# Graph network kernel: other places for the spline buffers, another order of SiLU, first spline turn and weight halves

### Which function is being tuned?

```python
h = relu(layernorm(x))                      # 1250 x 512
s, t = (h @ W) @ a[:512], (h @ W) @ a[512:]
e = leaky_relu(s[row] + t[col]); att = softmax of e over the edges of each row
agg = segment_sum(att * h[col], row)
x = x + silu(agg) @ base_w.T + einsum('nip,oip->no', b_splines(agg), spline_w)   # 8 bases
h = relu(layernorm(x))
for l in range(3): h = relu(batchnorm(normalised_adjacency @ (h @ W[l].T) + b[l]))
return x + h
```

### What was edited?

`kx`, the work buffer of the splines, moves from column Z4 (where `hH` lies) to Z4 + 3400, and `kh`, `km` and `ks1` go below it; the buffers of the later stages that lie on them swap in the same way. ScalarE's first SiLU stands right behind the last high half of the attention weights, ahead of the copies of group 3's sums; the first spline turn up to its squares stands ahead of the copies of group 4, and its value is finished before the second turn is begun, on ScalarE and VectorE. The weight scale is made one row earlier, two weight halves (high parts) go into the last rows of the attention loop, and the number made before the loop of turns goes from 10 to 8, with three more in the first two turns. The stores of `C16` (which frees the place of `BHL` and `ks0`) go two per row in the first five rows.

```diff
-SCALE_STEP, SQUARES_STEP = 7, 4
+SCALE_STEP, SQUARES_STEP = 6, 4
+WEIGHTS_AT = {7: 0, 8: 1}
-LATE = 10
-LATE_TURN = (1, 2, 2, 3, 3, 4, 5, 6)
+LATE = 8
+LATE_TURN = (0, 1, 1, 2, 2, 3, 3, 4, 5, 6)
...
-        kx = at("kx", Z4, [7, UC], F32)
+        kx = at("kx", Z4 + 3400, [7, UC], F32)
-        ks2 = [at("ks0", Z1 + 11424, [UC], F32), at("ks1", Z4 + 5856, [UC], F32)]
-        kh2 = at("kh", Z4 + 6696, [2, 2, UC], F16)
+        ks2 = [at("ks0", Z1 + 11424, [UC], F32), at("ks1", Z4 + 2560, [UC], F32)]
+        kh2 = at("kh", Z4, [2, 2, UC], F16)
-        km = at("km", Z4 + 8368, [UC], F16)
+        km = at("km", Z4 + 1672, [UC], F16)
...
@@ SyncE, row s of the attention
-                sp.dma_start(c16_dram[:, s, :], C16[:, s, :]).then_inc(c16_out, 16)
+                for t in range(2 * s, min(2 * s + 2, NT)):
+                    sp.dma_start(c16_dram[:, t, :], C16[:, t, :]).then_inc(c16_out, 16)
@@ ScalarE, row s of the attention, and behind the rows
                     aggregated(OUT_AFTER[s], 0, 2)
-            aggregated(3, 0, DC)
+                if s in WEIGHTS_AT:
+                    weights_high(WEIGHTS_AT[s])
...
             act.wait_ge(c16_out, 16 * NT)
+            silu_of(0, 0)
             act.wait_ge(att_low, NT)
-            q, full = place(NT - 1)
-            act.wait_ge(lo_in[q], full)
-            silu_of(0, 0)
             silu_of(0, 1)
             silu_high(0, 0)
             silu_high(0, 1)
-            for u in range(4):
-                weights_high(u)
+            aggregated(3, 0, DC)
+            weights_high(2)
+            weights_high(3)
             silu_of(1, 0)
             silu_of(1, 1)
             silu_high(1, 0)
             silu_high(1, 1)
-            for u in range(4, LATE):
-                weights_high(u)
-            aggregated(4, 0, DC)
+            weights_high(4)
+            weights_high(5)
+            for s in (NT - 2, NT - 1):
+                q, full = place(s)
+                act.wait_ge(hi_in[q], full)
+                act.wait_ge(lo_in[q], full)
             middle(0)
             nearest(0)
             clipped(0)
-            for n in range(NG * TURNS):
+            squares_of(0, turn_item(0))
+            aggregated(4, 0, DC)
+            weights_high(6)
+            weights_high(7)
+            turn_high(0)
+            middle(1)
+            nearest(1)
+            clipped(1)
+            middle(2)
+            nearest(2)
+            for u in range(LATE, 2 * KB):
+                if LATE_TURN[u - LATE] == 0:
+                    weights_high(u)
+            for n in range(1, NG * TURNS):
...
-                if n == 1:
-                    turn_high(0)
                 squares_of(n, i)
-                if n == 0:
-                    middle(1)
-                    nearest(1)
@@ VectorE, behind the attention
+            weights_low(0)
+            weights_low(1)
             silu_low(0, 0)
             silu_low(0, 1)
-            for u in range(4):
-                weights_low(u)
+            weights_low(2)
+            weights_low(3)
             silu_low(1, 0)
             silu_low(1, 1)
-            for u in range(4, LATE):
-                weights_low(u)
+            weights_low(4)
+            weights_low(5)
+            cube_outer(0, turn_item(0))
+            cube_inner(0)
+            spline(0, turn_item(0))
+            dve.wait_ge(agg_unit, DC * len(GROUP_TILES))
+            weights_low(6)
+            weights_low(7)
+            above(0)
+            turn_low(0)
+            upper(0)
+            lower(0)
+            for u in range(LATE, 2 * KB):
+                if LATE_TURN[u - LATE] == 0:
+                    weights_low(u)
-            for n in range(NG * TURNS):
+            for n in range(1, NG * TURNS):
-                fresh = n in (0, 2 * TURNS)
+                fresh = n in (1, 2 * TURNS)
@@ TensorE, behind group i of the attention
-                if i == 2:
+                if i == 1:
                     pe.wait_ge(sumsq_set, 1)
                     mm(bank[:, 3, 0:1], ones[:, :], wsc[:, 0:1], start=True, stop=True).then_inc(sumsq_done, 1)
```

More of the change, by code:

```diff
@@ L176, in build @@
         UC = PAIR * G
-        kx = at("kx", Z4, [7, UC], F32)
+        kx = at("kx", Z4 + 3400, [7, UC], F32)
         kr, ka, kb = kx[:, 0:3, :], kx[:, 3:5, :], kx[:, 5:7, :]
-        ks2 = [at("ks0", Z1 + 11424, [UC], F32), at("ks1", Z4 + 5856, [UC], F32)]
-        kh2 = at("kh", Z4 + 6696, [2, 2, UC], F16)
+        ks2 = [at("ks0", Z1 + 11424, [UC], F32), at("ks1", Z4 + 2560, [UC], F32)]
+        kh2 = at("kh", Z4, [2, 2, UC], F16)
         kh = [kh2[:, 0, :, :], kh2[:, 1, :, :]]
-        km = at("km", Z4 + 8368, [UC], F16)
+        km = at("km", Z4 + 1672, [UC], F16)
         BHL = at("BHL", Z1 + 6400, [RING, 2, PAIR, G], F16)
[L186 to L190, removed]
+        sqs = [at("sq0", Z4 + 3400, [DC, G], F32), at("sq1", Z4 + 5072, [DC, G], F32), at("sq2", Z4, [DC, G], F32)]
+        lnxs = [at("lnx0", Z4 + 6744, [G], F32), at("lnx1", Z4 + 7168, [G], F32), at("lnx2", Z4 + 1672, [G], F32)]
+        lnps = [at("lnp0", Z4 + 7592, [G], F32), at("lnp1", Z4 + 8016, [G], F32), at("lnp2", Z4 + 2096, [G], F32)]
+        YH = at("YH", Z4 + 3400, [NT, D], F16)
+        YL = at("YL", Z4 + 5960, [NT, D], F16)
         z5 = [Z5]
@@ L1301, in _ @@
                     turn_low(n - 1)
-                elif n:
+                elif n > 1:
                     silu_low(2, 1)
```

### What does the profiler show before the change?

The page is one execution under the profiler, slowest core; times in us unless marked ns, Lnnn a source line. Parts: engine busy times, 40 slices in busy tenths (PEclk is TensorE's granted clock), DMA queues, the critical chain, the costliest instruction groups (busy, mean ns, idle before and its releaser), DMA issues.

```text
span 623.4 us, 9440 instructions
## 1 busy us (share of the span) xinstructions
PE 579.1 (93%) x3797; PEld 379.2 (61%) x3797; DVE 438.1 (70%) x725; ACT 324.3 (52%) x412; POOL 46.1 (7%) x40
## 2 busy tenths in 40 slices
PE   4998959889949999999999999999999999999994
PEld 2766948779525555555555555687556865587552
DVE  7999799984759999996289779382466335552555
ACT  4568434446999989884498533043223333242112
POOL 1076000000000000000000011030200020000000
PEclk9999779999978999999999999999999999999999
DMA  8960066644600000000000000170200000000012
GB/s 303 345 237 2 3 148 133 133 116 106 233 0 1 1 0 2 1 0 1 1 0 2 1 1 3 40 278 1 69 0 1 1 0 2 1 0 2 35 48 82
DMA packets 40459, 36.36 MB, mean 58 GB/s; under 512 B 28414, under 2 KB 30078, under 8 KB 40288
## 3 DMA queue, kind: packets, MB, share of 16 engines
q1 hardware_dynamic: 40416, 35.76, 19.0%
HBM read 23.36 MB, written 5.84 MB: 47 GB/s over the span
## 4 chain that ended last, share of the span: by engine, by line
PE 67%; DVE 2%; ACT 0%; DVEq 0%; issue 0%; ACTq 0%
PE bank L1649 33%; PE bank L1734 20%; PE bank L1691 13%; DVE BHL L1214 1%; PE bank L1633 0%; PE bank L1627 0%; ACT Z L930 0%; DVE lnx L1323 0%; DVE BHL L1220 0%; DVE lnp L1321 0%; DVE kx L1181 0%; DVE kh L1203 0%; DVE Z L1430 0%; DVEq L1322 0%; ACTq L106 0%
## 5 line engine op out<-in xcount | busy, mean ns | idle before, releaser
L1649 PE MATMUL bank<-BHL,WKh 128*128 128x418 f16 x1152 | 206.4, 341 | 9.3 <-DVE BHL L1214 9.3
L1649 PEld LDWEIGHTS bank<-BHL,WKh 128*128 128x128 f16 x1152 | 111.8, 97 | 103.5 <-DVE BHL L1214 9.7
L1734 PE MATMUL bank<-C,YH 128*128 128x418 f16 x360 | 122.4, 340 | 0.0
L1734 PE MATMUL bank<-C,YL 128*128 128x418 f16 x360 | 122.3, 340 | 0.0
L1430 DVE SCALAR_TENSOR_TENSOR Z<-bank,yback,dvb 128x418 f32<-128x418 f32 x36 | 23.4, 651 | 51.7 <-PE bank L1734 51.7
L1607 PE MATMUL bank<-AT,hH 128*128 128x256 f16 (+1 forms) x200 | 45.8, 278 | 8.5 <-DMA AT<-HL 6.4
L1734 PEld LDWEIGHTS bank<-C,YH 128*128 128x128 f16 x360 | 35.3, 98 | 28.8 <-issue 0.8
L1734 PEld LDWEIGHTS bank<-C,YL 128*128 128x128 f16 x360 | 35.2, 98 | 28.0
L926 ACT ACTIVATE bnc<-bnm,tiny 128x1 f32<-128x1 f32 x12 | 3.5, 295 | 92.0 <-DVE bnm L1438 92.0
L888 ACT ACTIVATE YH<-bank,dvl 128x512 f16<-128x512 f32 x30 | 20.5, 687 | 56.6 <-PE bank L1691 56.6
L1376 DVE SCALAR_TENSOR_TENSOR YL<-bank,dvl,YH 128x512 f16<-128x512 f32 x30 | 22.0, 749 | 39.1 <-ACT YH L888 39.1
(11 more groups left out here) (219 smaller groups left out, 967.5 us busy)
## 6 DMA issues: line engine op xcount, KB each, us to landing
WKf<-in_wk SPq DMA_DIRECT2D x9, 1024.0 KB, 6.6
c_scratch<-C SPq DMA_DIRECT2D x10, 320.0 KB, 2.7
C<-c_scratch SPq DMA_DIRECT2D x1, 3200.0 KB, 10.0
GWf<-in_gwT SPq DMA_DIRECT2D x3, 1024.0 KB, 11.1
XT<-in_xT SPq DMA_DIRECT2D x1, 2500.0 KB, 8.9
outT<-Z SPq DMA_DIRECT2D x3, 625.0 KB, 3.1
hx<-in_x SPq DMA_DIRECT2D x1, 1280.0 KB, 7.0
Wt<-in_WT SPq DMA_DIRECT2D x1, 1024.0 KB, 9.3
```

The costliest lines, as they stand in the source:

```text
L1649: ins = mm(bank[:, 4 * (g % 2) + o, 0:G], lhs, rhs, start=(u == 0 and q == 0 and i == 0), stop=(u == UNITS - 1 and q == PAIR - 1 and i == 2))
L1734: ins = mm(bank[:, u % YB, 0:G], Y[:, j, o * P:(o + 1) * P], C16[:, j, g * G:(g + 1) * G], start=(j == 0 and i == 0), stop=(j == NT - 1 an ...
```

### How long did it take before?

| | |
|---|---|
| time, median of 3 runs | 627.69 us (625.93 to 631.6) |
| the profiled execution's own time | 625.6 us |
| its span | 623.4 us |
| PE busy | 579.1 us (93%), 3797 matmuls |
| DVE busy | 438.1 us (70%) |
| ACT busy | 324.3 us (52%) |
| POOL busy | 46.1 us (7%) |

### What was predicted before the run?

Behind the attention TensorE waits for ScalarE's program order: 1.3 + 9.3 + 1.7 = 12.3 us at stake. Less 1.9 and 0.5, that is 9.9 us off 627.7, giving 617.8 us, range 613.5 to 622.5.

### Did it help?

Run time went down by 1.3%.

| | before | changed |
|---|---|---|
| median of 17 runs | 625.93 us (623.55 to 633.22) | 619.22 us (614.11 to 623.83) |
| the profiled execution's own time | 625.6 us | 614.34 us |
| its span | 623.4 us | 612.2 us |
| ratio to before | | 0.987, 95% interval 0.9841 to 0.9898 |

The changed kernel is 1.3% faster, 8.1 us by the ratio. The ratio and its interval leave out executions over 1.5% slower than the fastest of their kernel, and they are not the quotient of the medians, which differ by 6.7 us. Its first profile lies 11.2 us of span under that of the kernel before, which is near the fast end of its own runs.

The account below looks back on a forecast made before the run.

Parts of the forecast that it names:

- 12.3 us at stake: TensorE behind the attention: waits of 1.3 and 9.3 us plus 1.7 us of lost clock, all to be won.
- a new wait ahead of the second turn: TensorE ahead of the second spline turn: values come two us behind the first turn's end; 1.9 us off the gain.
- 0.5 in the attention: In the attention: about 1.5 us lost by the earlier silu, about 1.0 given back by the earlier weight scale.
- the clock's 1.7: Behind TensorE's idle stretch: the first ten matmuls take 3.4 us at clock 0.50, which loses 1.7 us.
- first turn's values at 170: First spline turn: its values are there at about 170 us, while TensorE needs them at 176.5.
- the second turn's start at 187: Second spline turn: its values come at 187 us, two us behind the first turn's end at 185.
- 1.5 lost by the SiLU ahead of the copies: In the attention: the silu ahead of group 3's copies holds up group 4 by about 1.5 us.
- 1.0 won by the earlier weight scale: In the attention: making the weight scale earlier gives back about 1.0 us.
- The doubled stores: In the attention: they delay the first transposes; part of the 634 us case (slower by over 1%: 0.03).
- a wait that short did not lower the clock: TensorE ahead of the second turn: a two us wait costs no clock, as it read 1.00 across a 1.8 us gap.
- the three weight halves: ScalarE, halves 8 to 10: they stand before the second turn's values, put at 187 us, the new narrow place.
- The feared outcome: Turns one to four: VectorE and ScalarE fall behind, TensorE waits and loses clock; 634 us (slower by over 1%: 0.03).

### Why was the prediction right, and what its sum missed?

**The main cause.** Behind the attention TensorE waited for ScalarE, which does its work in program order. Before, it copied the last group's sums only after ten weight halves and began the first spline turn only after that copy; TensorE stood still for 1.32 us ahead of the second pair of SiLU units and 9.34 us ahead of the first spline turn, and its first ten matmuls behind that ran at the lower clock (0.50). With the spline buffers off the high halves of h, the turn's first steps run under the last aggregation group, from 153.9 us. Both waits are gone, one of 2.24 us ahead of the second turn is new, and the profiled execution is 9.7 us shorter from the start of the attention on. With the first turn made to wait for the last group again, and nothing else changed, the second turn started 4.1 us later and the kernel took 6.9 us more from the attention's start.

**The sum held where the clock held.** The forecast was 12.3 us at stake (two waits and the clock behind the longer one), less 1.9 for a new wait ahead of the second turn, less 0.5 in the attention: 9.9 us. Of the 12.3 us, the clock's 1.7 is 1.6 by the forecast's own rows (ten matmuls in 3.4 us for 1.8 at full clock). Measured in the first profile: a new wait of 2.24 us, 0.6 us lost up to the end of the last group (93.1 us from the attention's start for 92.5), 9.7 us in all. The forecast of the pieces was close as well: last copies by 162 (they ended at 160.6), first turn's values at 170 (at 167.5), the second turn's start at 187 (185.65), and all three are nearer still when the head, which ended 1.5 us earlier here, is taken out.

**Where it was lucky.** The 0.5 us in the attention was a difference of two terms: 1.5 lost by the SiLU ahead of the copies, 1.0 won by the earlier weight scale. The difference came out (0.6), but the second term seems to have been put too low: with the scale and two weight halves one row later the last group ended 3.9 us later and the kernel took 2.3 us more. The doubled stores stood in the forecast as a risk only, with no term in the sum; with single stores the kernel took 4.3 us more from the attention's start, so the new order of SiLU depends on them. And the time of 617.8 us is near the measured 619.22 in part because the median of three runs that it was taken off, 627.7, lies 1.8 us above that of 17 runs: the saving itself was put at 9.9 us and measured as 8.1 by the ratio and 6.7 by the medians.

**The step that failed: "a wait that short did not lower the clock".** It was read off one gap, given as 1.8 us, that had left the clock at full speed. The window of that row began inside the gap; the whole wait in the kernel before was 1.95 us long:

```profile
119.79 1.25 PE L1612 MATMUL bank<-AT,hH 128*128 128x256 f16 x10 [1.95 <-DMA AT<-HL]
```

In three profiles of the changed kernel the same wait of 2.24 us left the granted clock at 1.00 once; twice it fell (0.74 and 0.83 in the two stretches of 4 us around its end and behind it in one), and the kernel was 1.5 to 1.6 us longer from the attention on (549.1 and 549.0 us for 547.5). Over all 14 profiles, waits of 2.02 to 2.34 us came with a lower clock behind them in 6 of 11 cases. So the gain was 9.7 us in one profile and 8.2 in two. The 8.1 us by the ratio of the timed runs (0.987) fit the two, but that the clock makes up the difference to the forecast in the timed runs is not shown: their medians gain 6.7, 5.7 and 8.3 us in three sets, and the head varies too. The Trainium skill (TensorE: Matmul & The Clock Gate, Part 1: The HAM clock gate) states that the clock is throttled by default and that activity releases the throttle, and that the number of matmuls at the lower clock at the start of a kernel varies from run to run of the same kernel. It states this of the start; the traces here show such a variation behind a wait, with a cost of 0 once and of 1.5 to 1.6 us twice.

**What each part was worth,** from runs that undid one part and left the rest, in us of the span from the attention's start, beside the profile of the changed kernel that kept its clock. Letting the first turn wait for the last group again, as the old place of its buffer demands, cost 6.9: 4.1 of shift and 2.8 more, with the clock at 0.50 and 0.54 behind a wait of 6.4. One store of the counts per row again cost 4.3, since the first SiLU waits for the last store. The first two weight halves taken out of the attention rows cost 4.6 (2.7 of shift and 1.9 more), and the weight scale one row later 2.3. Finishing the first spline turn in itself won nothing (547.4 for 547.5): without it the wait of 2.24 us splits into 1.29 and 0.65. The costs add up to 18.1 us, more than the 9.7 that were won. That they overlap, each delaying the same chain of ScalarE, is likely but was not tested by undoing two at once.

**What the forecast got right about the narrow place.** It named the three weight halves that ScalarE makes ahead of the second turn's values. Moving them and the later ones to turns 2 to 6 took the wait away: the second turn starts 2.24 us earlier, the span is 2.5 us under the changed kernel's best profile, and the medians of the two kernels in the two sets that have both were 613.45 and 620.44 us, and 615.32 and 619.13 us. **The feared outcome** (both engines fall behind at every turn with two halves, 634 us) did not come: the changed kernel has one wait, ahead of the second turn, and none behind it, and even with two halves in each of five turns no wait stood behind the first turn. VectorE's turn is then 8.53 us long (from one turn's first operation to the next, 189.78 to 198.31 us), against TensorE's 8.66.

**Not settled.** Twelve matmuls on zeros in the gap of 2.24 us gave a median of 617.6 us and a profile with full clock; whether they spare the clock in most executions was not shown. The spread of the changed kernel's 17 runs (614 to 624 us) was not split up run by run, as only one of them has a trace. The medians order the kernels less clearly than the traces: single stores cost 4.3 us in the trace and 0.9 in the medians, the late scale 2.3 in the trace, while its median, 616.06 us, lies under all three of the changed kernel.

### What carries over to other kernels?

Where an engine works in program order and feeds the next stage, look for what it does before the first thing the next stage needs, and for the buffer that forbids doing it earlier; moving a buffer to another place was here worth 4.1 us of shift. Take pieces out of the chain until the wait is gone, then stop: a piece that fills the time in which another engine works for this one is free (two weight halves less left the engine idle for 2.09 us), and one moved ahead of its own input costs (copies moved ahead of the last unit of their group left it idle for 2.21 and 1.42 us). Count a short wait of TensorE twice, once as itself and once with the clock it may cost behind it, and compare profiles from a mark behind everything that the change does not touch.

### What did the runs show of the hardware?

**Short waits and the clock.** The 14 profiles together have 65 waits of TensorE of 0.8 us or more from 78 us to the end of the spline stage, each with matmuls at a granted clock of 1.00 ahead of it. What the clock read in the 4 us behind them:

| length of the wait | waits | clock behind it |
|---|---|---|
| 0.84 to 1.95 us | 36 | 1.00 in all |
| 2.02 to 2.34 us | 11 | 1.00 in five (2.02, 2.04, 2.13, 2.24, 2.30), 0.57 to 0.62 in six (2.07, 2.13, 2.16, 2.23, 2.24, 2.34) |
| 4.96 to 9.34 us | 18 | 0.50 to 0.54 in all |

The cost does not simply grow with the wait: beyond the shift it was 1.5 to 1.6 us behind 2.24 us, 1.9 behind 4.96 and 2.8 behind 6.38, but behind the 9.34 us of the kernel before the first ten matmuls lost 1.6.

**The head.** The head of the kernel, with the same instructions in all these runs, ended between 64.4 and 72.0 us, and the granted clock differed in it. TensorE from 16 to 32 and from 40 to 56 us, in the kernel before (head ends at 66.2 us), and in the first (64.7) and third (68.0) profile of the changed kernel:

```profile
16.00:32.00 16.00, 14.49 (x136) 1.00 1.00 347
...
40.00:56.00 16.00, 13.68 (x164) 1.00 0.06 20
```

```profile
16.00:32.00 16.00, 14.49 (x142) 0.51 0.99 348
...
40.00:56.00 16.00, 13.90 (x183) 0.94 0.05 17
```

```profile
16.00:32.00 16.00, 14.16 (x144) 0.50 1.00 360
...
40.00:56.00 16.00, 15.15 (x146) 0.60 0.01 3
```

Half the clock from 16 to 32 us went with no loss, while 0.60 from 40 to 56 us went with a head 3.3 us longer; the latest head, at 72.0 us, had 0.50 from 40 to 56 us. But the heads do not follow the clock of this stretch throughout: the seven with 0.92 to 0.94 there ended from 64.4 to 65.0 us, earlier than the five with 1.00, from 66.0 to 66.2 us. This is a coincidence of rows, not shown as a cause by a run. In medians of four to six runs such heads weigh as much as a difference of 2 us in the stage under study, which is why the kernels here are judged by marks within their traces first.
